# The join of the heads taken into the attention's block, in a two-layer kernel on one core

## The chip, the cores and the metric

The kernel runs on one core of one Trainium2 chip, in one launch. The metric is the device time of one execution in microseconds, the median of several runs. The engines of the core are TensorE (PE in the rows, PEld its weight loads), VectorE (DVE), ScalarE (ACT), GpSimd (POOL) and SyncE (SP), whose queue issues nearly all DMAs. Each runs its own queue of instructions in order and waits on semaphores.

## The reference

Four sequences (B = 4) of 1024 tokens with 128 features go through two layers with adaptive layer norm: a state-space scan and a mixture of experts, then an attention with a bias by distance and a block that holds a causal attention and a second mixture. The change touches the end of both attentions. In the reference these are:

```
# biased attention, 16 heads of 8
att = softmax(einsum('bhqd,bhkd->bhqk', q, k) * (1.0 / sqrt(HS)) + compute_bias(rel_emb, t, t))
o = einsum('bhqk,bhkd->bhqd', att, v)
o = transpose(o, (0, 2, 1, 3)).reshape(b, t, d)
x = x + ga * (o @ Wo.T)

# causal attention, 16 heads of 8
attn = softmax(where(causal, q @ k^T, neg))
ctx = (attn @ v) with the heads side by side
hidden = resid + (ctx @ o_w + o_b)
```

## The kernel before, in words

`attend` computes one attention, for all batches. It is called twice: from `biased_attention` (tag `ba_`, here "the first attention") and from `causal_sublayer` (tag `ca_`). Its work is cut into 16 units, numbered 0 to 15; unit u is batch u // 4 and a group of four heads, u % 4. A unit has 16 pieces of keys and queries in the first attention and 10 in the causal one, and two steps a piece: 32 and 20 steps a unit. The queries of a unit are taken in two halves of 512.

Before the exponentials of a half, the row maxima are needed. `ITEMS` lists the work on them: for each unit and half, "top turns" (TensorE multiplies queries by keys into one of two slots of PSUM banks 0 to 3, line 1129, and VectorE reduces them to maxima, line 1225), and then one transposition (line 1117), which VectorE reads out negated (line 1222). SP brings the negated maxima by four small DMAs into the operand `qop` (`largest`, line 1056), where they are one more row of the score product. The transposition of a half stands two items behind its last top turn, so the first two top turns of the next unit's first half come before that of this unit's second.

`plan()` spreads the items over the steps by a table of costs. TensorE's queue is, for each step: the two score matmuls (line 1155, into three banks that ScalarE empties with an exponential, line 1261), the items planned for the step, then half of the value product of the piece two pieces back (line 1174). At the first piece of a half TensorE waits for the maxima of that half (`mrow`). In the first attention, GpSimd multiplies the exponentials near the diagonal by the exponential of the bias (line 1307) before their value product; in the causal one it zeroes what lies beyond the diagonal (line 1297). When a half of a unit is done, ScalarE copies the sums out of PSUM (`copy_out`, line 1248) and SP stores them (`store`, line 1063) to DRAM, in `head_sums`: for each head eight rows of weighted values and a ninth with the sum of the weights.

VectorE ends with the items of unit 15, in both attentions well before ScalarE and TensorE end. In step 6 of unit 15, SP's `invert` loads the ninth rows of batches 0 to 2, waits until VectorE has inverted them (line 1234, behind all items), and writes them back.

`join_heads` is a block of its own behind the attention; no engine begins in it before all have ended the block ahead. It loads and inverts the weight sums of batch 3, and for each batch loads the weighted values (`num`) and, eight times over, the inverses (`den`), multiplies them (batch 0 on VectorE, line 1373, the others on GpSimd, line 1388), and multiplies the product by the output weights on TensorE (line 1399: 8 matmuls a batch, of two passes each in the trace). VectorE adds the result to `x` or `h` (line 1378) and takes the statistics of the next layer norm (`measure`, line 165). In the first attention the output weights are scaled by the gate first; in the causal one VectorE first adds the output bias to the whole of `h`.

## Time and profile before

| | |
|---|---|
| time, median of 3 runs | 2053.7 us (2053.7 to 2054.04) |
| the profiled execution, its own time | 2050.28 us |
| its span in the profile | 2048.6 us |
| busy: PE, DVE, ACT, POOL | 1669.4, 1526.2, 1175.5, 845.5 us (81, 75, 57, 41%) |
| mean granted TensorE clock | 0.91 |
| first attention: last copy out of PSUM ends | 1171.98 us |
| its join block: last statistics end | 1203.00 us |
| causal attention: last copy out of PSUM ends | 1722.79 us |
| its join block: last statistics end | 1751.21 us |

Busy time is a share of the whole span, over stages with different limits, so it does not tell what ends a stage. Times in rows are microseconds from the span's start. A time in brackets behind a row is how long the engine was idle before it, and the arrow says what ended that. The granted clock is a share of TensorE's full 2.4 GHz; 0.50 is 1.2 GHz.

### The profile page before, as it was taken

The page shows a single profiled execution, that of the slowest core. Times are in us where ns is not written, and L with a number is a line of the kernel's source. Part 1 is how long each engine was busy: PE and PEld are TensorE (multiplying, and loading weights), DVE is VectorE, ACT ScalarE, POOL GpSimd, SP SyncE. Part 2 cuts the span into 40 slices and gives each one's busy share as a digit, 9 for nine tenths or more (in the row PEclk, how much of TensorE's full clock was granted, in tenths as well). Part 3 has the DMA queues.
Part 4 walks back from the last instruction along what each step waited for, and adds up shares of the span by engine and source line. Part 5 has one row for each costly group of instructions (what it writes and reads, how often), then busy time and mean ns, then how long its engine had stood idle before and what let it go on. Part 6 is the DMA issues. An engine that isn't in the chain of part 4 may idle for free. (4 is left out here: it accounts for less than half of the span.)

```text
span 2048.6 us, 42003 instructions
## 1 busy us (share of the span) xinstructions
PE 1669.4 (81%) x15556; PEld 801.0 (39%) x15556; DVE 1526.2 (75%) x2697; ACT 1175.5 (57%) x2162; POOL 845.5 (41%) x1066
## 2 busy tenths in 40 slices
PE   5799999997899999999999727799999895501992
PEld 2666666664233333332333224233333332400771
DVE  4768788876899999999999377688888883650224
ACT  2322222225699898998988714487777775300332
POOL 1100000006488878878778525121212121175454
PEclk8789999998999999999999857699999998655996
DMA  2186000004111001001110035111111113111444
GB/s 81 63 136 92 0 0 0 0 0 143 34 21 37 20 22 37 20 22 30 27 22 5 20 90 154 34 34 32 36 39 39 39 24 93 53 47 53 137 134 144
DMA packets 96026, 103.06 MB, mean 50 GB/s; under 512 B 28289, under 2 KB 62801, under 8 KB 95345
## 3 DMA queue, kind: packets, MB, share of 16 engines
q1 hardware_dynamic: 91760, 92.33, 18.9%
q0 software_dynamic: 4096, 8.43, 1.2%
q8 instruction: 112, 1.84, 0.4%
q14 instruction: 58, 0.47, 0.1%
HBM read 63.65 MB, written 36.80 MB: 49 GB/s over the span
## 5 line engine op out<-in xcount | busy, mean ns | idle before, releaser
L1225 DVE TENSOR_REDUCE ba_at_top<-ps 128x2 f32<-128x1024 f32 x512 | 588.6, 1217 | 19.2 <-PE ps L1129 17.4
L1261 ACT ACTIVATE ba_at_ring<-ps 128x512 f32<-128x512 f32 x1024 | 556.8, 597 | 65.0 <-PE ps L1155 51.4
L1307 POOL TENSOR_TENSOR ba_at_ring<-ba_at_ring,rb_near 128x256 f32<-128x256 f32 (+2 forms) x640 | 482.3, 783 | 148.8 <-ACT ba_at_ring L1261 142.7
L1225 DVE TENSOR_REDUCE ca_at_top<-ps 128x2 f32<-128x1024 f32 (+3 forms) x384 | 348.7, 954 | 72.5 <-PE ps L1139 35.1
L1261 ACT ACTIVATE ca_at_ring<-ps 128x512 f32<-128x512 f32 (+1 forms) x640 | 318.7, 553 | 103.5 <-PE ps L1155 101.6
L1155 PE MATMUL ps<-qop,kop 49*128 49x512 bf16 (+3 forms) x1792 | 321.3, 367 | 37.2 <-DMA qop<-ca_at_negm 9.2
L1174 PE MATMUL ps<-ba_at_ring,ba_at_low 128*32 128x256 f32 (+1 forms) x4864 | 329.6, 358 | 12.7 <-ACT ba_at_osb L1248 9.9
L1129 PE MATMUL ps<-kop,qop 48*128 48x512 bf16 (+3 forms) x1792 | 313.9, 366 | 27.4 <-DVE ca_at_top L1225 10.0
L1297 POOL TENSOR_SCALAR_AFFINE_SELECT ca_at_ring<-ca_at_ring 128x512 f32<-128x512 f32 x128 | 79.7, 634 | 363.8 <-ACT ca_at_ring L1261 363.7
L520 ACT ACTIVATE gm_sg<-ps,gm_bias 128x512 f32<-128x512 f32 x128 | 87.9, 687 | 235.5 <-PE ps L460 235.5
L1155 PEld LDWEIGHTS ps<-qop,kop 49*128 49x128 bf16 x1792 | 81.4, 93 | 353.6 <-ACT ba_at_ring L1261 187.8
L1174 PE MATMUL ps<-ca_at_ring,ca_at_low 128*32 128x256 f32 (+1 forms) x2816 | 193.2, 356 | 13.2 <-issue 8.2
L1174 PEld LDWEIGHTS ps<-ba_at_ring,ba_at_low 128*32 128x32 f32 x4864 | 103.7, 108 | 170.5 <-issue 106.3
L604 DVE SCALAR_TENSOR_TENSOR gm_y<-ps,gm_w,gm_y 128x128 f32 (+1 forms) x512 | 144.0, 344 | 31.0 <-DVE gm_bef L377 16.9
L466 PEld LDWEIGHTS ps<-gm_w,gm_hc 128*128 128x128 f32 x1024 | 134.5, 192 | 62.6 <-issue 48.0
L652 POOL TENSOR_TENSOR gm_gated<-gm_y,row 128x512 f32 x8 | 10.1, 1265 | 350.9 <-DVE gm_y L604 350.9
L1129 PEld LDWEIGHTS ps<-kop,qop 48*128 48x128 bf16 x1792 | 95.4, 94 | 127.0 <-issue 41.6
L466 PE MATMUL ps<-gm_w,gm_hc 128*128 128x128 f32 x1024 | 135.4, 275 | 0.7 <-DVE gm_hc L592 0.7
L459 PE MATMUL ps<-hT,gm_w 128*128 (+1 forms) x256 | 133.9, 605 | 0.0
L460 PE MATMUL ps<-hT,gm_w 128*128 (+1 forms) x256 | 132.5, 599 | 0.0
L592 DVE SCALAR_TENSOR_TENSOR gm_hc<-ps,gm_bias,gm_sg 128x512 f32<-128x512 f32 x128 | 95.6, 747 | 44.6 <-ACT gm_sg L520 44.0
L1765 POOL DMA_INDIRECT expert_rows_out<-ex_eo,ex_to x64 | 61.3, 957 | 76.2 <-DVE ex_eo L1914 61.3
(316 smaller groups left out, 1724.6 us busy)
## 6 DMA issues: line engine op xcount, KB each, us to landing
cs_fc<-in_fc_w SPq DMA_DIRECT2D x32, 256.0 KB, 2.7
qk_parts<-ba_at_ring SPq DMA_DIRECT2D x24, 256.0 KB, 3.6
qop<-qk_parts SPq DMA_DIRECT2D x64, 96.0 KB
kop<-qk_parts SPq DMA_DIRECT2D x64, 96.0 KB
qk_parts<-ca_at_ring SPq DMA_DIRECT2D x24, 256.0 KB, 3.8
ex_xi<-expert_rows_in SPq DMA_DIRECT2D x16, 258.0 KB, 3.1
expert_rows_in<-gm_zero SPq DMA_DIRECT2D x1, 4096.0 KB
expert_rows_out<-gm_zero SPq DMA_DIRECT2D x1, 4096.0 KB
```

The lines of the kernel that those rows point to most:

```text
L459: nc.tensor.matmul(k.ps[:, A + e % 2, :], w1[:, e, :], k.hT[:, tok], start=True, stop=True)
L460: nc.tensor.matmul(k.ps[:, C + e % 2, :], w3[:, e, :], k.hT[:, tok], start=True, stop=True).then_inc(up, 1)
L466: ins = nc.tensor.matmul(k.ps[:, O + e % 2, j * P:(j + 1) * P], hc[:, e % 2, j * P:(j + 1) * P], w2[:, e, :], start=True, stop=True)
L520: nc.scalar.activation(sg[:, e % 2, :], k.ps[:, A + e % 2, :], ACT.Silu, bias=bias[:, 0, e:e + 1]).then_inc(silu, 1)
L592: nc.vector.scalar_tensor_tensor(hc[:, e % 2, :], k.ps[:, C + e % 2, :], bias[:, 1, e:e + 1], sg[:, e % 2, :], ALU.add, ALU.mult).then_inc ...
L604: ins = nc.vector.scalar_tensor_tensor(yt, k.ps[:, O + e % 2, j * P:(j + 1) * P], w[:, t, e], yt, ALU.mult, ALU.add)
L1129: ins = nc.tensor.matmul(k.ps[:, slot + s, 0:k1 - k0], qop[rows, g, pair, i * P:(i + 1) * P], kop[rows, g, pair, k0:k1], start=True, stop= ...
L1155: ins = nc.tensor.matmul(k.ps[:, B_BANK + bank_of(u, t + s), at:at + q1 - q0], kop[rows, g, pair, i * P:(i + 1) * P], qop[rows, g, pair, q ...
L1174: ins = nc.tensor.matmul(k.ps[32 * j:32 * j + 32, O_BANK, s0 - half * CH:s1 - half * CH], vs[:, u % 2, var, i, j, :], ring[:, ring_of(u, n ...
L1225: nc.vector.tensor_reduce(top[:, k0 // CH, half, :, pair, i % HB], k.ps[:, slot:slot + 2, 0:k1 - k0], AX.X, ALU.max).then_inc(a_read, 1)
L1261: nc.scalar.activation(ring[:, ring_of(u, n) * HG + t % HG, 0:width(n)], k.ps[:, B_BANK + bank_of(u, t), 0:width(n)], ACT.Exp).then_inc(ex ...
L1307: ins = nc.gpsimd.tensor_tensor(w, w, a.near[:, u % NG * HG + j, lo - (i - 1) * P:hi - (i - 1) * P], ALU.mult)
```

## The change

`join_heads` and its block are gone, and its work is in the block of `attend`, in five parts.

1. At step 8 of unit 13, SP waits for the stores of unit 12 and loads the output weights, the weight sums and the weighted values of batches 0 to 2. They lie in `hT` and in the operands' group 0, which no unit needs any more.
2. VectorE inverts the weight sums of batches 0 to 2 before the first item of unit 15 and not behind the last. Four steps after the step that holds that item (`OUT_STEP`), SP writes them back, waits for that write, and loads the inverses of batches 0 and 1, eight times over; those of batch 2 at step 6 of unit 15.
3. Behind its last item VectorE weighs batches 0 to 2, and in the causal attention adds the bias batch by batch.
4. TensorE multiplies batches 0 to 2 by the output weights in three "join turns" of eight matmuls, 4, 8 and 13 steps after the last planned item (`JOIN_STEPS`: steps 15, 19 and 24 of unit 15 in the first attention, 5, 9 and 14 in the causal one), in the slots of the top turns. VectorE adds them and takes their statistics.
5. Batch 3 follows behind the last store, its multiplication now on VectorE.

```diff
     STEPS, BEFORE_FIRST = plan()
+    last_step = max(s for s in range(len(STEPS)) if STEPS[s])
+    JOIN_STEPS = [last_step + 4, last_step + 8, last_step + 13]
+
+    OUT_STEP = min(s for s in range(len(STEPS)) for x in STEPS[s] if ITEMS[x][0] == NU - 1) + 4
+    first_of_last = min(x for x in range(len(ITEMS)) if ITEMS[x][0] == NU - 1)
...
-        few = a.low[:, 0:(B - 1) * P].rearrange("p (b q) -> p b q", b=B - 1)
+        spare = qop[:, 0, :, :].rearrange("p r n -> p (r n)").bitcast(F32)
+        wo = spare[:, 0:B * D].rearrange("p (b d) -> p b d", b=B)
+        few = spare[:, B * D:B * D + (B - 1) * P].rearrange("p (b q) -> p b q", b=B - 1)
+        num = k.hT[:].rearrange("p (b q) -> p b q", b=B)
+
+        den = [num[:, B - 1, :]] + [qop[:, g, :, :].rearrange("p r n -> p (r n)").bitcast(F32) for g in (1, 2, 1)]
...
+                def sums_in(b):
+
+                    sp.dma_start(few[:, b % (B - 1), :], weight_sums(a, b)).then_inc(few_in, 16)
+                    sp.dma_start(num[:, b, :], bass.AP(a.o.tensor, b * H * VA * L, [[VA * L, H], [L, HD], [1, L]])).then_inc(num_in[b], 16)
+
+                def sums_out(b):
+                    sp.dma_start(weight_sums(a, b), few[:, b % (B - 1), :]).then_inc(few_out, 16)
+
+                def spread(b):
+
+                    sp.wait_ge(few_out, (b + 1 if b == B - 1 else B - 1) * 16)
+                    sp.dma_start(den[b], bass.AP(a.o.tensor, b * H * VA * L + HD * L, [[VA * L, H], [0, HD], [1, L]])).then_inc(den_in[b], 16)
+
+                def early_sums(s):
+
+                    if s == (NU - 3) * NQ_ + (LAG + 2) * NPAIR:
+                        sp.wait_ge(pv_done, (NU - 3) * NP_)
+                        for half in range(2):
+                            sp.wait_ge(stored[half], (NU - 3) * HG * 16)
+                        sp.dma_start(wo, m_wo.unsqueeze(1).broadcast_to([P, B, D])).then_inc(wo_in, 16)
+                        for b in range(B - 1):
+                            sums_in(b)
+                    if s == OUT_STEP:
+                        sp.wait_ge(inverted, 1)
+                        for b in range(B - 1):
+                            sums_out(b)
+                        spread(0)
+                        sp.wait_ge(pv_done, (NU - 2) * NP_)
+                        spread(1)
+                    if s == (NU - 1) * NQ_ + (LAG + 1) * NPAIR:
+                        sp.wait_ge(pv_done, (NU - 1) * NP_)
+                        spread(2)
...
-                sp.wait_ge(few_out, (B - 1) * 16)
+                sp.wait_ge(num_ready, B - 1)
+                sums_in(B - 1)
+                sp.wait_ge(inverted, 2)
+                sums_out(B - 1)
+                spread(B - 1)
...
+                def join_turn(b):
+
+                    x = len(ITEMS) + b
+                    pe.wait_ge(num_ready, b + 1)
+                    pe.wait_ge(*((wo_in, 16) if a.causal else (wo_ready, 1)))
+                    pe.wait_ge(a_read, x - 1)
+                    for t in range(TB):
+                        ins = nc.tensor.matmul(k.ps[:, slot_of(x) + t // 4, (t % 4) * P:(t % 4 + 1) * P], num[:, b, t * P:(t + 1) * P],
+                                               wo[:, b, :], start=True, stop=True)
+                    ins.then_inc(a_filled, 1)
...
                             for x in STEPS[u * NQ_ + n * NPAIR + pair]:
                                 top_turn(x)
+                            if u * NQ_ + n * NPAIR + pair in JOIN_STEPS:
+                                join_turn(JOIN_STEPS.index(u * NQ_ + n * NPAIR + pair))
                             if owner >= 0 and value_parts(vn)[pair]:
                                 value_turn(owner, vn, pair)
...
+                join_turn(B - 1)
...
+                    if x == first_of_last:
+                        dve.wait_ge(few_in, (B - 1) * 16)
+                        nc.vector.reciprocal(few, few).then_inc(inverted, 1)
                     dve.wait_ge(a_filled, x + 1)
...
+                def weigh_sums(b):
+                    dve.wait_ge(num_in[b], 16)
+                    dve.wait_ge(den_in[b], 16)
+                    nc.vector.tensor_tensor(num[:, b, :], num[:, b, :], den[b], ALU.mult).then_inc(num_ready, 1)
+
+                def add_rows(b):
+
+                    x = len(ITEMS) + b
+                    rows = a.dst[:, b * TB:(b + 1) * TB, :]
+                    dve.wait_ge(a_filled, x + 1)
+                    if a.causal:
+                        dve.wait_ge(ob_added, b + 1)
+                    nc.vector.tensor_tensor(rows, rows, k.ps[:, slot_of(x):slot_of(x) + 2, :].rearrange("p s (t d) -> p (s t) d", d=D),
+                                            ALU.add).then_inc(a_read, 1)
+                    dve.wait_ge(a_read, x + 1)
+                    measure(nc, k, a.dst, range(b * TB, (b + 1) * TB))
...
+                dve.wait_ge(wo_in, 16)
+                if not a.causal:
+
+                    nc.vector.tensor_tensor(wo, wo, k.row[:, 1, :, :], ALU.mult).then_inc(wo_ready, 1)
+                weigh_sums(0)
+                add_bias(0)
+                weigh_sums(1)
+                add_bias(1)
+                add_rows(0)
+                weigh_sums(2)
+                add_bias(2)
+                add_bias(3)
+                add_rows(1)
+                add_rows(2)
+                dve.wait_ge(few_in, B * 16)
+                nc.vector.reciprocal(few[:, 0, :], few[:, 0, :]).then_inc(inverted, 1)
+                weigh_sums(3)
+                add_rows(3)
...
-def join_heads(nc, k, m, a, dst, before):
```

What stands in each queue, first VectorE's in the causal attention, around the change from unit 14 to 15. Before (1225 the reductions, 1222 the negated maxima, 1234 the inversion):

```order
L1225 TENSOR_REDUCE ca_at_top<-ps 128x2 x14
L1230 TENSOR_TENSOR ca_at_top<-ca_at_top 128x16
L1225 TENSOR_REDUCE ca_at_top<-ps 128x2 x2
L1222 TENSOR_SCALAR ca_at_negm<-ps 16x128
L1225 TENSOR_REDUCE ca_at_top<-ps 128x2 x8
L1222 TENSOR_SCALAR ca_at_negm<-ps 16x128
L1225 TENSOR_REDUCE ca_at_top<-ps 128x2 x14
L1230 TENSOR_TENSOR ca_at_top<-ca_at_top 128x16
L1222 TENSOR_SCALAR ca_at_negm<-ps 16x128
L1234 RECIPROCAL ca_at_low<-ca_at_low 128x384
```

The same place after (lines 1279, 1284, 1276 and 1269 are the same operations; 1290 weighs a batch, 1307 adds the bias):

```order
L1279 TENSOR_REDUCE ca_at_top<-ps 128x2 x14
L1284 TENSOR_TENSOR ca_at_top<-ca_at_top 128x16
L1269 RECIPROCAL qop<-qop 128x384
L1279 TENSOR_REDUCE ca_at_top<-ps 128x2 x2
L1276 TENSOR_SCALAR ca_at_negm<-ps 16x128
L1279 TENSOR_REDUCE ca_at_top<-ps 128x2 x8
L1276 TENSOR_SCALAR ca_at_negm<-ps 16x128
L1279 TENSOR_REDUCE ca_at_top<-ps 128x2 x14
L1284 TENSOR_TENSOR ca_at_top<-ca_at_top 128x16
L1276 TENSOR_SCALAR ca_at_negm<-ps 16x128
L1290 TENSOR_TENSOR hT<-hT 128x1024
L1307 TENSOR_TENSOR cs_h<-cs_h,cs_ob 128x1024
```

The inversion has moved from behind the last maxima to before the first reductions of unit 15, and so ahead of the second maxima of unit 14.

TensorE's queue in the causal attention, from step 4 of unit 15 on. Before (1155 scores, 1174 values):

```order
L1155 MATMUL ps<-qop,kop 128x256 x2
L1174 MATMUL ps<-ca_at_ring,ca_at_low 32x256 x4
L1155 MATMUL ps<-qop,kop 128x256 x2
L1174 MATMUL ps<-ca_at_ring,ca_at_low 32x256 x4
L1155 MATMUL ps<-qop,kop 128x512 x2
```

After (1192 scores, 1211 values, 1233 the join turn):

```order
L1192 MATMUL ps<-qop,kop 128x256 x2
L1211 MATMUL ps<-ca_at_ring,ca_at_low 32x256 x4
L1192 MATMUL ps<-qop,kop 128x256 x2
L1233 MATMUL ps<-qop,hT 128x128 x8
L1211 MATMUL ps<-ca_at_ring,ca_at_low 32x256 x4
L1192 MATMUL ps<-qop,kop 128x512 x2
```

The first join turn stands between the scores and the values of step 5; the other two stand likewise in steps 9 and 14.

SP's queue in the first attention, around the last maxima (1056 before, 1068 after). Before (1063 the stores, 1077 and 1080 the inversion's loads and writes):

```order
L1077 DMA ba_at_low<-head_sums 128x1x128 [waits ba_at_stored1,ba_at_stored0,ba_at_pv_done]
L1077 DMA ba_at_low<-head_sums 128x1x128 x2
L1080 DMA head_sums<-ba_at_low 16x8x128 [waits ba_at_inverted]
L1080 DMA head_sums<-ba_at_low 16x8x128 x2
L1056 DMA qop<-ba_at_negm 1x4x128 [waits ba_at_a_read]
L1056 DMA qop<-ba_at_negm 1x4x128 x3
```

After (1075 the stores, 1094 a load of the inverses):

```order
L1075 DMA head_sums<-ba_at_osb 9x512 [waits ba_at_o_copied]
L1075 DMA head_sums<-ba_at_osb 9x512 x3
L1094 DMA qop<-head_sums 128x1x1024 [waits ba_at_few_out,ba_at_pv_done]
L1068 DMA qop<-ba_at_negm 1x4x128 [waits ba_at_a_read]
L1068 DMA qop<-ba_at_negm 1x4x128 x3
```

The wait for the inversion and its three writes no longer stand ahead of the last maxima; one load of inverses does.

## Rows read from the trace of the kernel before

**Rows 1.** Busy time by stretch: us; each engine's busy us (instructions); TensorE clock; DMA share; GB/s.
```profile
1088.00:1127.00 39.00, 37.34 (x434) 12.13 (x434) 38.13 (x37) 35.31 (x66) 31.46 (x44) 1.00 0.03 5
...
1148.30:1153.00 4.70, 4.65 (x30) 0.92 (x30) 0.00 (x0) 3.07 (x6) 1.82 (x4) 0.50 0.00 0
...
1185.00:1190.00 5.00, 3.75 (x16) 3.49 (x16) 1.75 (x4) 0.00 (x0) 1.65 (x1) 0.50 1.05 254
...
1672.00:1698.00 26.00, 24.19 (x344) 9.79 (x340) 22.44 (x28) 20.79 (x42) 5.38 (x9) 1.00 0.04 8
...
1698.00:1700.00 2.00, 0.59 (x10) 0.18 (x6) 1.61 (x3) 1.08 (x2) 0.33 (x1) 1.00 0.00 0
```

**Rows 2.** Timeline, last unit, first attention: start, us, engine, line, operation, count, idle before.
```profile
1140.25 2.53 DVE L1234 RECIPROCAL ba_at_low<-ba_at_low 128x384 f32<-128x384 f32 x1
...
1144.71 2.57 SPq L1056 DMA_DIRECT2D qop<-ba_at_negm  x4
...
1148.35 0.61 PE L1155 MATMUL ps<-qop,kop 49*128 49x512 bf16 x2 [3.63 <-DMA qop<-ba_at_negm]
```

**Rows 3.** The same timeline, steps later in that unit that ScalarE paces.
```profile
1155.96 0.64 PE L1174 MATMUL ps<-ba_at_ring,ba_at_low 128*32 128x256 f32 x8
...
1156.72 0.39 PE L1155 MATMUL ps<-qop,kop 49*128 49x512 bf16 x2
...
1160.62 7.66 ACT L1261 ACTIVATE ba_at_ring<-ps 128x512 f32<-128x512 f32 x14 [0.21 <-PE ps L1155]
```

**Rows 4.** Timeline, end of the first attention and its join block.
```profile
1171.40 0.58 ACT L1248 COPY ba_at_osb<-ps 128x512 f32<-128x512 f32 x1 [3.13 <-PE ps L1174]
...
1174.98 0.60 SPq L1354 DMA_DIRECT2D ba_jo_few<-head_sums  x1
...
1177.30 0.95 DVE L1369 RECIPROCAL ba_jo_few<-ba_jo_few 128x128 f32<-128x128 f32 x1 [34.52 <-DMA ba_jo_few<-head_sums]
...
1185.43 3.75 PE L1399 MATMUL ps<-ba_jo_wo,ba_jo_num 128*128 128x128 f32 x16 [14.14 <-DVE ba_jo_num L1373]
...
1194.94 1.86 PEld L1399 LDWEIGHTS ps<-ba_jo_wo,ba_jo_num 128*128 128x128 f32 x16 [0.79 <-POOL ba_jo_num L1388]
...
1196.54 1.26 DVE L1378 TENSOR_TENSOR x_tok<-x_tok,ps 128x512 f32<-128x512 f32 x2
...
1201.36 1.64 DVE L165 BATCH_NORM_STATS2 stats<-x_tok 128x6 f32<-128x128 f32 x8
```

**Rows 5.** Timeline, end of the causal attention and its join block.
```profile
1722.21 0.58 ACT L1248 COPY ca_at_osb<-ps 128x512 f32<-128x512 f32 x1 [1.82 <-PE ps L1174]
...
1726.46 0.56 SPq L1354 DMA_DIRECT2D ca_jo_few<-head_sums  x1
...
1749.57 1.64 DVE L165 BATCH_NORM_STATS2 stats<-cs_h 128x6 f32<-128x128 f32 x8
```

**Rows 6.** DMA issues of both attentions' ends: count, KB each, median us to landing.
```profile
ba_jo_den<-head_sums SPq DMA_DIRECT2D x4, 512.0 KB, 8.7
...
ba_jo_wo<-in_ba_wo SPq DMA_DIRECT2D x1, 256.0 KB, 2.9
...
head_sums<-ba_at_low SPq DMA_DIRECT2D x3, 64.0 KB, 2.1
...
head_sums<-ca_at_low SPq DMA_DIRECT2D x3, 64.0 KB, 2.8
```

**Rows 7.** Timeline, causal attention, unit 14: TensorE's transposition of the row maxima.
```profile
1674.16 0.09 PEld L1117 LDWEIGHTS ps<-cst,ca_at_top 128*16 128x16 f32 x1 [0.36 <-DVE ca_at_top L1225]
```

**Rows 8.** VectorE's lines L1230 and L1488: ns least/median/most, first and last start.
```profile
L1230 DVE TENSOR_TENSOR ba_at_top<-ba_at_top x32: 174/657/830, 525.6 to 1138.9; 128x16 f32<-128x16 f32 x32
...
L1488 DVE TENSOR_TENSOR cs_h<-cs_h,row x6: 1224/1224/3252, 1208.4 to 1220.8; 128x1024 f32<-128x1024 f32 x6
```

**Rows 9.** Timeline of SP's queue, first attention, around unit 13's start.
```profile
1053.06 1.35 SPq L1063 DMA_DIRECT2D head_sums<-ba_at_osb  x4
...
1063.44 2.44 SPq L1056 DMA_DIRECT2D qop<-ba_at_negm  x4
```

96 lines of the change are left out of this document (14 added, 82 removed).

## The prediction

> **What bounds the kernel now.** First I read the busy time by stretch [rows 1]. In a whole unit of the first attention (39 us, 1088 to 1127) VectorE is busy 38.1 us: it is the bound, and all that is put into its queue ahead of the last unit moves the rest. In a unit of the causal attention (26 us) it is busy 22.4 and TensorE 24.2; neither is full, but they take turns. Then the timeline of the last unit of the first attention [rows 2, 3]: once the row maxima are done (1140.3) VectorE has no more scores to reduce, and ScalarE sets the pace with two exponentials a step, 7.66 us for 14 of them or 1.09 a step. Third the timeline of the end of each attention [rows 4, 5]. From the end of the last copy out of PSUM to the last statistics instruction of the join block, 1171.98 to 1203.00 is 31.0 us in the first, and 1722.79 to 1751.21 is 28.4 us in the second. In these 59 us nothing else runs: this is what the change is after.
>
> **What the change removes: the tails.** After it, only batch 3 is joined behind the attention, as a chain in which each link waits for the one before. Worked out from the end of the last copy out:
> - to the issue of the weight sums' load: 3.0 us in the first (1174.98), 3.7 in the second (1726.46) [rows 4, 5]. A block boundary goes out of it; the rows don't show it apart, and I take 0.3 us (bounds 0 and the 1.6 from the end of the stores' issue to the load): 2.7 and 3.4.
> - load to reciprocal: 1174.98 to 1177.30, 2.3.
> - reciprocal of 128 columns and its handover: 1.0.
> - writing it back: 2.1 and 2.8, the landing of 64 KB writes in the two attentions [rows 6].
> - the load of 512 KB of denominators. The trace has none that is alone. 256 KB take 2.9 us from issue to landing [rows 6], and 256 KB more at the 254 GB/s of the join's own loads [rows 1] 1.0 us: 3.9. Bounds: 2.9, and 8.7, the median of the four loads of this very kind, which shared the engines with up to six others; it is near the first that it has to be, since it goes alone.
> - the multiplication of 1024 columns on VectorE: 1.2 alone [rows 8], with its wait 1.3.
> - eight matmuls: 1185.43 to 1189.18 at half clock, since TensorE has idled before them as it did then: 3.75, with the wait 3.9.
> - one addition of 1024 columns from PSUM: 1.3 (two of 512 are 1.26).
> - eight statistics: 1.64, with the wait 1.7.
>
> Sum of the first: 2.7 + 2.3 + 1.0 + 2.1 + 3.9 + 1.3 + 3.9 + 1.3 + 1.7 = 20.2, against 31.0: 10.8 saved. Second: 3.4 and 2.8 in place of 2.7 and 2.1 make 21.6, against 28.4: 6.8 saved. Together 17.6. The bias of the causal attention (one long addition before) goes into VectorE's idle time inside the last unit and costs nothing there, since VectorE has no reductions left there.
>
> The Trainium skill (DMA: Bandwidth & Descriptors, "Anatomy of one DMA") gives a DMA about 2.0 us fixed and 436 GB/s for the rest, fitted for another issuing path; by that 512 KB would take 3.2 us, and each tail would be 0.7 us shorter. The trace's 2.9 us for 256 KB lies above the 2.6 of that rule, so the sum does not use it.
>
> **What it adds: the reciprocal in VectorE's stream.** The 384-column reciprocal took 2.53 us behind all reductions [rows 2]. Now it stands in front of the last unit's first reduction, ahead of the row maxima of unit 14, second half. VectorE has next to no idle time in a unit of the first attention [rows 1], so all 2.5 us move. In the causal attention VectorE has 3.6 us idle a unit, but TensorE's transposition of the maxima waits for VectorE's reads just there (1674.16) [rows 7], and all that TensorE does next is queued behind it: the scores shift by 2.5, ScalarE starves for it, and I see nothing behind that would catch it up. Bounds 0.5 to 2.5 each; I take 2.5.
>
> **The stall in the first attention.** SP waited in the old inversion for the reciprocal's end (1142.8) and then issued three writes, so the last row maxima, read just before the reciprocal began at 1140.25, were issued only at 1144.71, and TensorE idled 3.63 us, from 1144.72 to 1148.35 [rows 2]. This wait goes. What is late next: VectorE ends its maxima at 1142.8 (with the 2.5), then scales the weights (0.7) and multiplies batch 0 (1.3), so about 1144.9. TensorE ends the scores of step 15 at about 1146.6 (1144.72 less the values' 0.64, plus the 2.5), does the first join turn (1.86, below) and then the values, and comes to step 16 at about 1149.0. The maxima, issued at 1142.9, land 3.6 us later as they did then (1144.71 to 1148.35), at 1146.5, and are no longer what it waits for. So the first join turn and the reciprocal fill the old gap: 1149.0 against 1148.35, +0.6. The old gap also had a price behind it: the granted clock is 0.50 from 1148.3 to 1153.0 [rows 1], that is 1.2 GHz after the 3.6 us without work, and three steps took 4.7 us in place of three times 1.09. That gives back 1.4.
>
> **The join turns inside.** Eight matmuls at full clock take 1.86 us of weight loads back to back (1194.94) [rows 4]. In a step paced by ScalarE the values begin at 1155.96 and take 0.64, and the next score pair begins at 1156.72 [rows 3]: TensorE has 0.12 us a step to spare, and PSUM holds scores for little more than one step. So a turn starves ScalarE for 1.86 - 0.12 = 1.7. First attention, turns 1 and 2 (steps 19 and 24): 3.4; turn 0 is in the old gap. Causal: turn 0 at step 5 stands among 256-column pieces where ScalarE waits for TensorE anyway, 1.9; turns 1 and 2 (steps 9 and 14) 1.7 each: 5.3. Bounds 0.5 (if the turn falls into waits) to 3.75 (at half clock) each. The data are there in time by my count: the denominators of batch 2 are issued at step 6 of the last unit and needed at step 24 (14 in the causal attention), 18 steps or some 20 us later, against a landing of 4.
>
> **Two small costs, in the first attention.** VectorE's small `tensor_tensor` on two SBUF operands takes 657 ns in the median where GpSimd multiplies beside it, and 174 at its least; a 1024-column one took 3252 ns beside a GpSimd multiplication, in place of 1224 [rows 8]. The weighing of batches 0 to 2 and of the output weights is of this kind and runs beside GpSimd's multiplications by the bias, which TensorE's values wait for. I put 0.7 us on it (0 to 4). The Trainium skill (SBUF — State Buffer, "Who interferes with whom") says the same of the kind: two SBUF inputs take the read interface that VectorE shares with GpSimd for the whole instruction, and the other blocks. By that rule each of the four operations could also hold GpSimd up by its whole length. The loads of the first three batches (1.9 MB, some 7.6 us at 254 GB/s) start once the last stores of unit 12, issued from 1053.06 to 1054.4, have landed, so about 1056, and the row maxima of unit 13's second half are issued at 1063.44 [rows 9]; 0.3 us for what queues behind (0 to 5).
>
> **The sum.** First attention: +0.6 - 1.4 + 3.4 + 1.0 - 10.8 = -7.2. Causal: +2.5 + 5.3 - 6.8 = +1.0. Together -6.2 us. The profiled execution took 2050.28 us (span 2048.6 and 1.7 around it), so it would be 2044.1; the median of the runs shown is 2053.7, 3.4 above it, and I forecast 2047.5. A difference under 0.2% (4.1 us) can't be told from none here.
>
> **Rivals.**
> - *The turns are cheap.* TensorE hides them in its waits, so that they cost 0.5 each, and half of the two reciprocals is absorbed: 5 x 1.2 + 2.5 = 8.5 less, 2039.0. For it: TensorE is busy only 24.2 of 26 us a unit in the causal attention. Against: the 0.12 us a step of rows 3. Chance 0.14.
> - *The maxima queue behind the early loads.* All go through SP's queue: two bursts of 1 to 1.9 MB in each attention. If the maxima of unit 13 in the first attention wait for all of it, TensorE stands up to 5 us longer at step 16 there, with the rest as forecast: 2047.5 + 5 = 2052.5, no change that can be told. For it: SP issues seven transfers in a row ahead of them. Against: about seven microseconds lie between the first issue and the maxima. Chance 0.22.
> - *Slower: the clock falls.* If TensorE's 2.5 us wait for the reciprocal is enough to take the clock to 1.2 GHz, as the 3.6 us wait did, and the turns then run at half clock: the 1.4 isn't given back, each of two falls costs 1.4, and five turns cost 1.9 more each: -6.2 + 1.4 + 2.8 + 9.5 = +7.5, 2061.2. For it: [rows 1], 0.50 behind 3.6 us. Against: the clock was 1.00 from 1698 to 1700, where TensorE worked only 0.59 of 2 us. It decides from a wait of between 1.4 and 3.6 us. Chance 0.10.
> - *The change doesn't do what it says*: turn 2 waits for its denominators and the rest with it, so that the tail stays as it was but for batch 3's queueing: near 2053. Against: the 20 us above. Chance 0.04.
>
> **How the numbers follow.** The forecast has 0.50. Its own spread (reciprocal 0.5 to 2.5 twice, turns, denominators up to 2 us later twice) is about 5 us on either side, so a fifth of it lies above 2049.6. Faster by over 0.2%: 0.14 + 0.40 + 0.04 of the second rival = 0.58. Within: 0.10 of the forecast, 0.15 of the second rival and 0.04 of the fourth = 0.29. Slower: the third's 0.10 and 0.03 of the second, if it goes beyond its bound, 0.13. The range for 8 in 10 takes in the first rival's upper half and the second: 2039.5 to 2055.
>
> **What would show it.** Per step: the reciprocal of 384 columns between two reductions, with no idle on VectorE, and the units 14 and 15 later by 2.5 us; no wait of TensorE over 1 us at step 16 of the first attention's last unit, and a granted clock of 1.00 there; ScalarE's idle time before the exponentials behind each turn, 1.7 us; tails of 20.2 and 21.6 us from the last copy out to the last statistics. The forecast is wrong if the two tails together save under 14 us, if the turns starve ScalarE by over 2.5 us each, or if the granted clock falls at unit 14.

## The result, and the profile after

| | median, us | runs | ratio to before, 95% interval |
|---|---|---|---|
| before | 2053.8 | 20 | |
| changed kernel | 2048.1 | 20 | 0.9974 [0.9964, 0.9984] |
| changed kernel, measured again | 2048.3 | 12 | 0.9971 [0.9958, 0.9984] |

The change gains 0.26% to 0.29%, 5 to 6 us, against 6.2 forecast. The profiled execution took 2050.58 us (span 2048.9), 2.5 above its median; that of before took 2050.28, 3.5 below its own. The two spans (2048.6 and 2048.9) thus hardly differ, and the profiles have to be read stage by stage.

First the end of the first attention in the changed kernel, from the timeline (start us, us, engine, line, operation, count, idle before):

```profile
1175.85 0.58 ACT L1340 COPY ba_at_osb<-ps 128x512 f32<-128x512 f32 x1 [3.19 <-PE ps L1211]
...
1179.02 0.58 SPq L1085 DMA_DIRECT2D qop<-head_sums  x1
...
1181.29 0.95 DVE L1324 RECIPROCAL qop<-qop 128x128 f32<-128x128 f32 x1 [14.21 <-DMA qop<-head_sums]
1189.26 1.22 DVE L1290 TENSOR_TENSOR hT<-hT,qop 128x1024 f32<-128x1024 f32 x1 [7.02 <-DMA qop<-head_sums]
1194.22 1.22 DVE L1299 TENSOR_TENSOR x_tok<-x_tok,ps 128x1024 f32<-128x1024 f32 x1 [3.74 <-PE ps L1233]
1195.48 1.65 DVE L165 BATCH_NORM_STATS2 stats<-x_tok 128x6 f32<-128x128 f32 x8
```

Only batch 3's chain is left: from 1176.43 to 1197.13 it is 20.7 us, against 31.0 in [rows 4]. VectorE waits 14.2 us and then 7.0 us in it, and does 5.0 us of work. The causal tail, by the same instructions (last copy out at 1727.54, last statistics at 1747.79), is 21.3 against 28.4 in [rows 5].

In the last unit of the first attention the stall of [rows 2] is gone. The row maxima are issued as soon as VectorE has read them, and the first join turn stands where TensorE waited:

```profile
1144.40 0.28 DVE L1276 TENSOR_SCALAR ba_at_negm<-ps 16x128 bf16<-16x128 f32 x1 [0.45 <-PE ps L1154]
...
1144.71 2.44 SPq L1068 DMA_DIRECT2D qop<-ba_at_negm  x4
...
1148.43 2.05 PE L1233 MATMUL ps<-qop,hT 128*128 128x128 f32 x16
```

The busy time by stretch (us, each engine's busy us with instructions, clock, DMA share, GB/s) has the granted clock at 1.00 there, against 0.50 in [rows 1], and at 0.50 in a place where before had 1.00, the start of the causal attention's last unit:

```profile
1146.00:1151.00 5.00, 4.75 (x48) 2.58 (x48) 2.03 (x3) 3.63 (x7) 5.00 (x7) 1.00 0.00 1
...
1666.00:1669.00 3.00, 0.73 (x16) 0.47 (x12) 2.97 (x4) 1.34 (x3) 0.64 (x1) 0.89 0.01 3
1669.00:1677.00 8.00, 7.33 (x69) 2.97 (x71) 4.12 (x7) 2.89 (x7) 2.25 (x4) 0.50 0.12 28
```

That is where the new reciprocal stands:

```profile
1666.31 2.54 DVE L1269 RECIPROCAL qop<-qop 128x384 f32<-128x384 f32 x1
...
1669.19 0.38 PE L1154 MATMUL ps<-cst,ca_at_top 128*16 128x128 f32 x1 [2.46 <-DVE ca_at_top L1279]
...
1670.74 1.09 ACT L1353 ACTIVATE ca_at_ring<-ps 128x512 f32<-128x512 f32 x2 [3.40 <-PE ps L1192]
```

In [rows 7] the same transposition waited 0.36. Now TensorE waits 2.46 us for VectorE, and then works at half clock (1.2 GHz), 7.33 of 8 us. Against the profile of before, the work behind it is 5.9 us later than the work ahead of it (ahead of the wait it ran 7.25 us earlier than in before, behind it only 1.36).

**Two tables for all kernels.** Profiles of one kernel differ by a few us in stages that the edits don't touch, so I compare intervals within a profile. A is from VectorE's first negated row maxima after 1040 us (1043.62 in before, 1044.67 in the changed kernel) to the first operation behind the first attention's join (1204.2, 1198.3). B is from there to the same operation behind the causal attention's join (1751.5, 1750.5). The last three columns are the granted clock of a stretch, in us from the span's start: the first attention's reciprocal, the causal one's, and the end of the causal scores. The names of the kernels are explained with the experiments.

| kernel | median, us | A | B | 1100–1112 | 1655–1680 | 1688–1712 |
|---|---|---|---|---|---|---|
| before | 2053.8 | 160.6 | 547.3 | 1.00 | 1.00 | 1.00 |
| before again | one run | 161.5 | 556.6 | 1.00 | 1.00 | 0.79 |
| before, maxima free | 2050.6 | 156.3 | 556.3 | 1.00 | 1.00 | 0.72 |
| changed | 2048.1 | 153.6 | 552.2 | 1.00 | 0.80 | 0.93 |
| changed again | 2048.3 | 155.2 | 553.4 | 0.86 | 0.86 | 0.79 |
| loads later | 2047.9 | 154.1 | 552.9 | 0.86 | 0.80 | 0.93 |
| split, 10 items early | 2047.5 | 153.5 | 552.1 | 1.00 | 0.93 | 0.86 |
| 192 columns | 2042.2 | 153.9 | 548.8 | 1.00 | 1.00 | 0.79 |
| 3 columns | 2038.4 | 152.8 | 546.7 | 1.00 | 1.00 | 0.93 |
| turns behind | 2040.5 | 154.0 | 544.5 | 0.72 | 0.86 | 0.93 |
| both, split early | 2041.9 | 150.8 | 550.8 | 1.00 | 0.86 | 0.79 |
| both, split placed | 2036.9 | 150.9 | 540.7 | 1.00 | 1.00 | 0.93 |
| both, late reciprocal | 2037.4 | 152.6 | 544.0 | 1.00 | 1.00 | 0.72 |
| the same again | one run | 151.7 | 545.8 | 1.00 | 1.00 | 0.72 |

The second table is finer. Every profile has the same exponentials on ScalarE (1040 in the first attention, 656 in the causal one). Take the start of one less the start of the same one in the first profile of before: by how much this lag grows from one exponential to a later one is what that stretch costs, in us. The stretches end at the exponentials which in before start at 1059.75, 1079.95, 1111.92 and 1167.69 us, and at 1652.08, 1691.87 and 1720.02 us. They hold the maxima behind the early loads, the reciprocal, and the last unit of the first attention; then the reciprocal of the causal attention, and the rest of it (end of the scores, join turns).

| kernel | early loads | reciprocal | last unit | causal: reciprocal | causal: rest |
|---|---|---|---|---|---|
| before again | 0.0 | 0.0 | −0.5 | 0.6 | 3.9 |
| before, maxima free | 0.0 | −0.3 | −4.9 | 0.4 | 3.9 |
| changed | 1.3 | 2.0 | 0.0 | 5.9 | 6.7 |
| changed again | 1.0 | 3.6 | 0.0 | 4.9 | 8.5 |
| loads later | 0.0 | 3.7 | 0.0 | 6.1 | 6.7 |
| split, 10 items early | 1.0 | 2.1 | 0.0 | 4.6 | 7.2 |
| 192 columns | 2.5 | 0.8 | 0.0 | 1.3 | 8.6 |
| 3 columns | 2.0 | −0.2 | 0.0 | 0.0 | 6.7 |
| turns behind | 1.1 | 4.5 | −2.1 | 4.9 | 1.2 |
| both, split early | 0.0 | 2.1 | −2.1 | 6.7 | 2.9 |
| both, split placed | 1.2 | 1.3 | −2.2 | 0.9 | 1.2 |
| both, late reciprocal | 3.0 | 0.0 | −0.9 | 0.2 | 3.9 |
| the same again | 1.0 | 0.0 | 0.6 | 0.1 | 3.8 |

### The profile page after: what moved, and what is told of

The parts are those of the page before. It is cut to its first block and busy times, and to the rows that moved or that the text cites. A ratio compares the mean times of both kernels' runs of the same rounds, so it can differ in the third digit from the quotient of the medians.

```text
span 2048.9 us, 41993 instructions
## 1 busy us (share of the span) xinstructions
PE 1670.4 (82%) x15555; PEld 802.4 (39%) x15556; DVE 1533.4 (75%) x2698; ACT 1175.9 (57%) x2162; POOL 836.3 (41%) x1060
```

## The experiments

**The changed kernel again.** No edit.

> The changed kernel once more. If its gain is real it comes out at a ratio of about 0.997 to the kernel before (2047 to 2049 us against 2053.8). One thing to see besides: theory A holds that the reciprocal of 384 columns in the causal attention's last unit (2.5 us on VectorE, during which TensorE waits 2.5 us) is what takes TensorE's granted clock to 0.50 for the stretch 1669 to 1677 us, so it should fall there again in this run's profile. Rival B holds that the fall was an accident of the one profiled execution: then the clock stays at 1.00 there in most profiles and the stretch is 3 to 4 us shorter.

2048.3 us, 0.9971 [0.9958, 0.9984]. The clock fell again at the causal reciprocal, and in this profile also at the first attention's:

```profile
1100.00:1112.00 12.00, 8.95 (x81) 2.53 (x83) 10.30 (x10) 6.76 (x14) 7.25 (x14) 0.86 0.13 36
1655.00:1680.00 25.00, 21.37 (x270) 8.57 (x268) 19.93 (x24) 15.32 (x33) 5.38 (x9) 0.86 0.12 30
```

In the clock column 1655–1680 all four profiles with a 384-column reciprocal ahead of the last unit are below 1.00 (0.80, 0.86, 0.80, 0.86), behind a wait of TensorE of 2.46 us each time. So is each of the two whose first part comes too early (below), and none of the other eight. This fall belongs to the edit: theory A. In the first attention TensorE waits 1.99 us for the reciprocal in the first profile, and the clock stays up; in the other three with 384 columns it waits 2.62 or 2.63 us, and the clock falls. There the stretch costs 3.6 to 4.5 us instead of 2.0 (second table).

**A reciprocal of three columns.** The inversion of the other sums is left out.

```
-nc.vector.reciprocal(few, few)
+nc.vector.reciprocal(few[:, :, 0:1], few[:, :, 0:1])
```

> In both attentions the reciprocal in the stream is taken of one column for each of batches 0 to 2 instead of 128 (3 columns, about 0.1 us, instead of 384 and 2.5 us); the inversion of the other weight sums is left out, and everything else, the join turns included, stays. Theory A (the reciprocal costs 2.0 us in the first attention and 5.9 us in the causal one, where the wait that it makes also takes the clock down): about 7 to 8 us less than the changed kernel, near 2040.5 us (ratio to before 0.9935), and the granted clock stays at 1.00 where the reciprocal of the causal attention was. Rival B (the clock falls there by chance, and the reciprocal costs only its own 2.5 us twice at most): 4 to 5 us less, near 2043.5 us. Rival C (the reciprocal is covered by VectorE's slack): within 1 us of the changed kernel.

2038.4 us, 0.9926 [0.9908, 0.9944]: 9.9 us less than the changed kernel measured beside it. The clock reads 1.00 in the stretch, and TensorE's longest wait for VectorE's maxima there is 0.2 us:

```profile
1655.00:1680.00 25.00, 23.32 (x336) 9.67 (x334) 21.53 (x28) 19.81 (x41) 5.39 (x9) 1.00 0.25 63
```

B is 546.7 against 552.8 (the mean of 552.2, 553.4 and 552.9), 6.1 less, and A 1.5 less (152.8 against 154.3). In the second table the reciprocal's stretch costs nothing here, against 2.0 to 3.7 us in the first attention and 4.9 to 6.1 us in the causal one; together that is some 9 of the 9.9 us on average. Theory A, and if anything it was too low: an instruction of 2.5 us, once in each attention, costs more than the whole change gains.

**Half the columns.** `few[:, :, 0:64]` in the same place; the other half stays uninverted.

> The changed kernel with the reciprocal in the stream taken of 64 columns for each of batches 0 to 2 (192 instead of 384, about 1.3 us instead of 2.5 us on VectorE; the inversion of the other half is left out). It asks at which length the wait that it makes costs more than itself. With 384 columns TensorE waits 2.46 us in the causal attention and the granted clock falls to 0.50 behind it; with 3 columns it stays at 1.00, and the time is 9.9 us less. Theory A (the price has two parts, VectorE's own time, in proportion to the columns, and a fall of the clock that comes with the long wait only): the clock stays at 1.00 at 1667 to 1677 us, TensorE waits about 1.2 us, the interval between the two attentions' ends is near 549 us (552.2 with 384 columns, 546.7 with 3), and the time is near 2042 us. Rival B (a wait of about 1.2 us at this place takes the clock down as well): the clock reads 0.50 there, and the time is within 2 us of 2047.

2042.2 us, 0.9948 [0.9931, 0.9966]; B is 548.8, as theory A had it (549). The instruction takes 1.34 us, TensorE waits 1.26, and the clock stays up:

```profile
1664.96 1.34 DVE L1269 RECIPROCAL qop<-qop 128x192 f32<-128x192 f32 x1
...
1666.64 0.28 PE L1154 MATMUL ps<-cst,ca_at_top 128*16 128x128 f32 x1 [1.26 <-DVE ca_at_top L1279]
```

From 3 to 192 columns B grows by 2.1, from 192 to 384 by 4.0, at 1.2 us of VectorE's time each. The second table parts them better: over the causal reciprocal 0.0, 1.3 and 4.9 to 6.1 us for 3, 192 and 384 columns. The second half brings the fall of the clock with it. The medians (3.8 and 6.1) point the same way, but their intervals are too wide to part them.

**The join turns behind the last value turn.**

```
-if u * NQ_ + n * NPAIR + pair in JOIN_STEPS: join_turn(...)
...
-join_turn(B - 1)
+for b in range(B): join_turn(b)
```

VectorE weighs batches 0 to 2 in a row, adds the biases, and adds batches 1 and 2 behind batch 3's reciprocal.

> The reciprocal in the stream stays, but all three join turns of batches 0 to 2 (scaling, product with the output weights, bias) stand behind the last value turn of the attention, ahead of batch 3's own. In the changed kernel's profile the turns between value turns cost 3.4 us in the first attention and 6.7 us in the causal one (3.5 + 1.45 + 1.8, clock dips included), while the tail has idle time: TensorE and VectorE wait 7.0 us in front of batch 3's scaling in the first attention for the chain of its sums. Theory A (turns between value turns delay these by their whole price, and behind the last value turn they are hidden in that wait): 8 to 10 us less than the changed kernel, near 2039 us (ratio to before 0.993), tails of still about 21 us. Rival B (the work put in the tail queues ahead of the reciprocal of batch 3 and of its sum, each turn worth 2 to 3 us there; the turns were nearly free between the value turns): within 2 us of the changed kernel or slower, 2047 to 2052 us, tails of 25 us.

2040.5 us, 0.9935 [0.9915, 0.9955]: 7.8 less. The tails hardly grow, 21.0 and 21.9 us, because the turns fill waits that were there. Of the first attention's tail:

```profile
1174.74 1.22 DVE L1298 TENSOR_TENSOR x_tok<-x_tok,ps 128x1024 f32<-128x1024 f32 x1 [26.91 <-PE ps L1233]
...
1178.23 0.95 DVE L1318 RECIPROCAL qop<-qop 128x128 f32<-128x128 f32 x1 [0.59 <-DMA qop<-head_sums]
...
1186.42 1.23 DVE L1289 TENSOR_TENSOR hT<-hT,qop 128x1024 f32<-128x1024 f32 x1 [1.68 <-DMA qop<-head_sums]
```

The waits of 14.21 and 7.02 us are 0.59 and 1.68 here. Theory A's mechanism, with a gain just under its 8 to 10 us. By the second table the turns cost 2.1 us in the first attention (last unit, 0.0 against −2.1) and 5.5 in the causal one (6.7 against 1.2, of profiles with the same short fall of the clock). A is only 0.3 less, because in this profile the clock fell behind the reciprocal for longer (0.72), and its stretch costs 4.5 us. There is a second fall at step 16, where turn 0 no longer covers a wait for GpSimd:

```profile
1150.62 0.64 PE L1211 MATMUL ps<-ba_at_ring,ba_at_low 128*32 128x256 f32 x8 [1.79 <-POOL ba_at_ring L1395]
...
1151.69 1.08 PE L1211 MATMUL ps<-ba_at_ring,ba_at_low 128*32 128x256 f32 x8
```

GpSimd is late because one of its multiplications took 3.31 us beside VectorE's weighings, which themselves took their usual 1.2 us each. The same multiplication took 2.17 us in the changed kernel and 0.73 in the kernel before with its maxima free, which weighs nothing there. From the changed kernel:

```profile
1145.97 2.17 POOL L1399 TENSOR_TENSOR ba_at_ring<-ba_at_ring,rb_near 128x256 f32<-128x256 f32 x1 [2.05 <-ACT ba_at_ring L1353]
```

This fits the forecast, which had turn 0 of the first attention nearly free where it was.

**The early loads later.** These are the output weights, three loads of weight sums and three of weighted values. The expectation below names them loosely.

```
+LOAD_STEP = max((NU - 3) * NQ_ + (LAG + 2) * NPAIR, <the step behind unit 13's second maxima>)
-if s == (NU - 3) * NQ_ + (LAG + 2) * NPAIR:
+if s == LOAD_STEP:
```

> The seven loads of the join's weights, biases and residual parts are issued behind unit 13's second half of maxima instead of ahead of them. Theory A (in the first attention these loads on the same queue hold the maxima up, TensorE waits 1.45 us there, and the next block's start is about 1.3 us later for it): 1 to 1.5 us less than the changed kernel, near 2047.0 us, and no wait of TensorE for the negated maxima at about 1070 us. Rival B (the offset there was noise, or the loads only move the delay to unit 14): within 0.4 us of the changed kernel.

2047.9 us, 0.9970 [0.9958, 0.9982]. The wait for the negated maxima (1.45 and 1.20 us in the two profiles of the changed kernel) is gone, and so is its cost in the second table (1.3 and 1.0 us there, 0.0 here). So theory A's mechanism is shown at its place. In the whole time, 1.3 us is less than the interval can tell: the median is 0.3 us less, which is rival B's number, and A is 154.1, between 153.6 and 155.2.

**The reciprocal in three, the first of them early.**

```
+SPLIT_AT = [first item of unit 15 - d for d in (10, 5, 0)]
-if x == first_of_last: ... reciprocal(few, few)
+if x in SPLIT_AT: ... reciprocal(few[:, e, :], few[:, e, :])
```

> The reciprocal of 384 columns in the stream is split into three of 128 (0.9 us each, 2.7 us together), placed 10 and 5 VectorE items ahead of the old place and at it; the join turns stay between the value turns as in the changed kernel. The one-column reciprocal has already shown that the whole reciprocal is worth 9.9 us. Theory A (a wait of 2.5 us at one place takes the clock down, waits of under 1 us don't, and part of each short one is taken up by the buffers ahead): the clock stays at 1.00 in the causal attention's last unit, and the time is 4 to 6 us below the changed kernel, near 2043.5 us. Rival B (what counts is VectorE's time, 2.5 us at either attention, in one piece or in three): within 1 us of the changed kernel, 2047.5 to 2049 us, the clock falling in the causal attention all the same or the time lost without it.

2047.5 us, 0.9967 [0.9954, 0.9980]: 0.7 us less than the changed kernel, rival B's number. But the trace shows another reason than rival B's:

```profile
1655.68 0.95 DVE L1272 RECIPROCAL qop<-qop 128x128 f32<-128x128 f32 x1 [2.31 <-DMA qop<-head_sums]
```

and in the busy time by stretch:

```profile
1660.00:1663.00 3.00, 3.00 (x28) 1.08 (x28) 2.40 (x4) 1.21 (x3) 0.00 (x0) 0.50 0.00 0
```

In the causal attention the first part stood ahead of its data. VectorE waited 2.3 us for them, TensorE waited 1.76 us for VectorE, and the clock fell behind that; the stretch costs 4.6 us. The other two parts (1662.04 and 1668.79) left it at 1.00.

**Both edits together, with this split.**

> The three short reciprocals in the stream together with the join turns behind the last value turn. Theory A (the split is worth 4 to 6 us and the turns 7.8, which add up): 2035 to 2037 us, slower than the kernel with the reciprocal behind the scores by what the three short ones still cost (3 to 5 us). Rival B (the split brings nothing): near 2040.5 us.

2041.9 us, 0.9938 [0.9923, 0.9953]: rival B's number again. TensorE waits 2.83 us at the same place, the clock falls (0.86), and the stretch costs 6.7 us. So neither kernel tests short reciprocals that wait for no data.

**Both, with the parts 6 and 3 items ahead of the old place and 3 behind it.**

> Three reciprocals of 128 columns in the stream, now 6 and 3 VectorE items ahead of the old place and 3 behind it, so that none of them comes before the sums have landed (the split 10 items ahead waited 2.3 us for them in the causal attention, and the clock fell behind that wait), and the join turns behind the last value turn. Theory A (short reciprocals that wait for no data leave the clock up in the causal attention and cost at most their own 0.9 us each): against 2040.5 us with the one reciprocal of 384 in its place and 2041.9 us with the badly placed split, near 2036 us, the clock at 1.00 in unit 15's first 20 us. Rival B (only VectorE's time counts): 2040 to 2041 us.

2036.9 us, 0.9929 [0.9904, 0.9955]. The clock is 1.00 over the causal reciprocals, and no wait of TensorE there is over 0.6 us:

```profile
1655.00:1680.00 25.00, 22.66 (x323) 9.13 (x320) 22.56 (x28) 19.34 (x39) 5.18 (x9) 1.00 0.23 58
```

B is 540.7, the least of all kernels, 3.8 below the same kernel with one long reciprocal. Over the causal reciprocal the second table has 0.9 us against 4.9, over that of the first attention 1.3 against 4.5. The same 2.8 us of VectorE's time cost less in pieces: theory A by the trace. By the medians alone (3.6 us less, intervals that overlap) it is likely, not shown, and the profiled execution of this kernel was the fastest of its six.

**The kernel before with its maxima free.** The old wait for the inversion and its writes go behind the last maxima; nothing else.

> The kernel before, with one edit: SyncE's wait for the first reciprocal and its writes stand behind the last maxima's transfer instead of ahead of it, so that TensorE's wait of 3.6 us in the first attention is gone, and nothing else of the change is made (tails stay at about 31 and 28 us). Theory A: 3.6 us of wait and about 1.4 us that the clock's fall costs behind it, near 2048.8 us (ratio 0.9976): this edit alone would be worth about as much as the whole change, whose other gains (tails, 17.3 us) are eaten by what it adds. Rival B (the stall's clock fall costs nothing, or the wait only moves to the tail, where the writes now come later): 2050.5 to 2053.8 us.

2050.6 us, 0.9983 [0.9969, 0.9997]. The wait of 3.6 us is gone, the clock reads 1.00 from 1144 to 1153, and the last copy out (1165.70) comes 122.6 us after A's start (1043.10) instead of 127.8 (1171.40 less 1043.62): 5.2 saved inside the attention, where 3.6 and 1.4 were expected. The tail gives 0.9 back, so A is 4.3 shorter than 160.6. The trace shows theory A's mechanism, but its time was 2048.8; the 2050.6 measured is at the edge of rival B's range. By the medians (3.4 us of 5.6) this edit alone has more than half of the change's gain; its interval, 0.6 to 6.4 us, is too wide to hold that for certain.

**Both edits, with the reciprocal behind the last scores.**

```
-OUT_STEP = <first step with items of unit 15> + 4
+OUT_STEP = max(last_step + 1, (NU - 1) * NQ_ + LAG * NPAIR + 1)
```

> Both costs taken out at once: the reciprocal of batches 0 to 2 stands behind VectorE's last score item, its writes and spreads behind the last maxima, and all join turns behind the last value turn. With the turns alone moved the time was 2040.5 us, with the reciprocal alone made small 2038.4 us, against 2048.2 us for the changed kernel. Theory A (the two costs are apart and add up, and the chain of sums, about 12 us long, still ends before the last value turn): 2048.2 - 7.8 - 9.9 = 2030.5 us, tails of about 21 us, no fall of the clock in the causal attention's unit 15 at the reciprocal's old place. Rival B (the late chain is not over when the turns want it, or the reciprocal behind the scores now delays VectorE's evictions of the value turns and takes the clock down there): 2034 to 2040 us, tails above 23 us or a wait of TensorE of over 2 us near the value turns.

2037.4 us, 0.9915 [0.9899, 0.9932]: level with the placed split as the fastest, 16.5 us under before, but 7 above theory A. Rival B's number, with two losses in the trace. The late chain brings the weighing to where GpSimd multiplies:

```profile
1153.34 10.80 POOL L1392 TENSOR_TENSOR ba_at_ring<-ba_at_ring,rb_near 128x384 f32<-128x384 f32 x8 [2.60 <-ACT ba_at_ring L1346]
...
1153.42 2.00 DVE L1284 TENSOR_TENSOR hT<-hT 128x1024 f32<-128x1024 f32 x1 [7.27 <-DMA hT<-head_sums]
...
1160.30 0.65 PE L1209 MATMUL ps<-ba_at_ring,ba_at_low 128*32 128x128 f32 x16 [3.27 <-POOL ba_at_ring L1392]
```

Eight multiplications take 10.8 us where, in the kernel with the free maxima, four take 3.87; VectorE's three weighings take 2.00, 1.59 and 1.55 instead of 1.21; TensorE waits 3.3 us. The Trainium skill (SBUF — State Buffer, "Who interferes with whom") names this pair: VectorE's instruction with two SBUF inputs against one of GpSimd that reads SBUF. Here the trace agrees, and both sides pay. The second loss is the clock at the end of the causal scores: 0.72, and 3.9 us in the last column of the second table, where the two other kernels without turns there and with one short fall have 1.2. The maxima that queue behind the early loads cost 3.0 us more in this profile, but 1.0 in the second one of this kernel.

**Before again, and this kernel again.**

> The kernel before once more, for its profile alone. At the end of the causal attention's scores TensorE waits 1.7 us for VectorE's last four reductions in every kernel; the granted clock behind that wait stayed at 1.00 in the one profile of the kernel before, and read 0.50 for 8 to 14 us in those of the kernel with the free maxima and of the kernel with the late reciprocal. Theory A (this fall is a toss of each execution, and no part of what the edits do): it is as likely as not here too; if it comes, the stretch behind it reads 0.50 to 0.6 for 8 us or more and the attention ends 3 to 5 us later than in the first profile. Rival B (the fall comes from the edits): the clock stays at 1.00 there again.

> The kernel with the late reciprocal and the turns behind the last value turn once more, for its profile. The same question as for the kernel before: theory A: the clock's fall at the end of the causal attention's scores is a toss, and in a profile without it the interval between the two attentions' ends is near 539 us instead of 544.0, the span near 2032 us; rival B: it falls again at 1688 to 1690 us, in the same way.

The kernel before took 2060.7 us in this execution, and B is 556.6 instead of 547.3. TensorE waits 1.41 us for VectorE's last reductions at the same place in both profiles of it (the expectation says 1.7; it is 1.40 or 1.41 in all fourteen). Behind the wait, in the second profile:

```profile
1700.42 0.27 PE L1117 MATMUL ps<-cst,ca_at_top 128*16 128x128 f32 x1 [1.41 <-DVE ca_at_top L1230]
1700.62 1.08 PE L1174 MATMUL ps<-ca_at_ring,ca_at_low 128*32 128x128 f32 x16
```

The clock over the 12 us behind it (the last number but two), in that profile:

```profile
1700.00:1712.00 12.00, 10.41 (x101) 3.36 (x101) 2.41 (x4) 7.01 (x16) 2.50 (x4) 0.57 0.09 24
```

and in the first:

```profile
1700.00:1712.00 12.00, 9.10 (x129) 3.21 (x128) 2.83 (x2) 10.21 (x22) 2.16 (x4) 1.00 0.10 24
```

One program, one wait, and the clock fell in one execution and not in the other. The fall costs 3.9 us (second table), and the last copy out of PSUM comes 4.7 us later after B's start (523.3 against 518.6). The rest of the 9.3 us in B is something else, the old join block: 33.0 us against 28.4, because GpSimd waited longer for its loads before the multiplications of the last two batches. In the first profile and in the second:

```profile
1741.60 2.35 POOL L1388 TENSOR_TENSOR ca_jo_num<-ca_jo_num,ca_jo_den 128x1024 f32<-128x1024 f32 x1 [0.76 <-DMA ca_jo_num<-head_sums]
...
1749.21 2.35 POOL L1388 TENSOR_TENSOR ca_jo_num<-ca_jo_num,ca_jo_den 128x1024 f32<-128x1024 f32 x1 [2.61 <-DMA ca_jo_num<-head_sums]
```

In the clock column 1688–1712 13 of 14 profiles are below 1.00, but they are of two kinds. In eight the clock falls within 2.5 us of the end of this wait and is down for 7 to 14 us in all. In the other five (changed, loads later, 3 columns, turns behind, both with the split placed) it stays up for some 4 us and falls only behind a second, short wait of 0.73 us, for 3.4 us, as here in the changed kernel:

```profile
1698.40:1702.40 4.00, 2.58 (x47) 1.14 (x48) 3.67 (x5) 2.77 (x6) 0.98 (x2) 1.00 0.02 5
1702.40:1705.80 3.40, 3.40 (x20) 2.37 (x21) 1.14 (x2) 1.10 (x4) 2.84 (x3) 0.51 0.29 51
```

The one profile with neither is the one that the prediction was made from. Both kinds are found with and without the change, so the fall is no consequence of it; how often each comes in a given kernel, the runs don't settle. The late-reciprocal kernel fell both times (0.72, 0.72), so the profile without a fall, which theory A spoke of, did not come; B stayed near 545.

## Why the prediction was right

The total came out right in part by luck: one term was less than half of what it cost, another gained more than forecast, and they nearly cancel.

- **Tails, 20.2 and 21.6 us.** Measured 20.7 and 21.3: right. Link by link, the last load took 4.7 us from issue to the multiplication instead of 3.9, and the multiplication, matmuls and addition 0.3 us less than their terms; the rest is within 0.2. Against the first profile of before that saves 17.4 us, with 17.6 forecast. But the old tails vary (table below), and against their average it is 22.
- **First attention, −7.2.** A is 154.3 on average (153.6, 155.2, 154.1) against 161.05 (160.6, 161.5): −6.7. The last copy out came 3.4 us later in the first profile, against 3.6 forecast. Its parts were a little off. The reciprocal cost 2.0 us where the clock stayed up and 3.6 to 3.7 where it fell, and the maxima behind the early loads 1.0 to 1.3 instead of 0.3. The collision with GpSimd, 0.7, did happen, on GpSimd's side: 2.17 us instead of 0.73 for one multiplication, while VectorE's weighings of batches 0 and 1 ran at 1.21 us (batch 2's took 1.37). The first join turn covers it.
- **The stall's price, 3.6 and 1.4.** The edit of before alone saved 5.2 inside the attention: right. In the second profile of before the price was 0.5 less.
- **The reciprocal in the causal attention, +2.5.** This is the step that failed. It costs 4.9 to 6.1 us (second table; B is 6.1 less with three columns), since the clock falls to 0.50 behind TensorE's wait of 2.46 us. The prediction had that as its third rival and gave it 0.10, and one of its own tests of failure, a fall of the clock at unit 14, came true. The reason given against it was that the clock was 1.00 from 1698 to 1700 [rows 1], where TensorE worked 0.59 of 2 us, and from this it took that only waits of 1.4 to 3.6 us are in doubt. But the 2.5 us of the reciprocal lie inside those bounds, so the reason did not speak against it. And that row is of the one profile in which the clock stayed up; behind the same wait it is 0.57 in the second profile of before.
- **Turns, 1.7 to 1.9 each.** In the causal attention 3.5, 1.45 and 1.8 in the first profile, read from how much later the copies and exponentials behind each come. In the first of these the clock dips (TensorE's 16 records take 3.10 us from 1703.66, against 2.05 in the first attention), and the two kernels without turns that have the same dip lose 1.2 us by it, so the turns themselves cost 5.5 against 5.3 forecast. The 3.5 also met the prediction's test of over 2.5 us for a turn. Moving all turns saved 7.8 us.
- **Why the sum held all the same.** These are the intervals from B's start to the last copy out of the causal attention, and the tails from there to the last statistics:

| profile | B's start to last copy out | causal tail | first tail |
|---|---|---|---|
| before | 518.6 | 28.4 | 31.0 |
| before again | 523.3 | 33.0 | 32.4 |
| before, maxima free | 521.7 | 34.3 | 32.0 |
| changed | 529.8 | 21.3 | 20.7 |
| changed again | 531.5 | 20.8 | 20.9 |
| loads later | 531.0 | 20.9 | 20.8 |

On average the causal attention grew by 9.6 us up to the last copy (forecast 7.8), and its tail shrank by 10.9 (forecast 6.8). The first operation behind the new tail comes 0.8 us later after it than behind the old, which leaves −0.6 for B, against +1.0. Against the first profile of before alone, B was 4.9 longer (552.2 against 547.3). That profile had neither the fall of the clock at the end of the scores nor the long waits of the old join block, and the prediction took it for the rule; it also left out the new kernel's fall behind the reciprocal. The errors have opposite signs. The step that adds 3.4 us from the profiled run to the median carried the first of them over without naming it. Three profiles of each kind are few, and those of the old kind ran 3.5 us under, 6.9 and 4.5 us over their medians, so these averages are rough.

- **The rivals.** "The turns are cheap" is refuted, "the maxima queue behind the early loads" came true in kind (1.2 to 1.4 us of wait) and not in size (5). "The clock falls" happened in the causal attention each time and in the first in three of four profiles, while the turns did not all run at half clock. VectorE waited for inverses only in the tails, so the fourth did not happen.

## What to carry to other kernels

A change can be right in every stage it was made for and still give most of it back through one instruction: here the tails gave 17 to 22 us, and a reciprocal of 2.5 us, once in each attention's stream, took 10 of them. Ask of any long instruction on an engine that feeds TensorE how long TensorE then stands still, count the half-clock stretch behind it, and cut it in pieces, each placed after its data are sure to be there. Put added matmuls where the trace shows a wait that is there anyway, behind the last product here. And before a single profile is used as an argument that the clock does not fall at a place, or that a stage has a certain length, look at a second one.

## What was not expected of the hardware

- The same program, with the same wait of 1.41 us, had the granted clock at 1.00 over the next 12 us in one execution and at 0.57 in another, which cost 3.9 us. The old join block alone varied from 28.4 to 34.3 us in three profiles, by GpSimd's waits for loads. The runs of the kernel before spread from 2041.9 to 2059.9 us within one set of 16.
- The granted clock fell to 0.50 during or behind all eight waits of TensorE for VectorE of 2.46 to 2.83 us in the two attentions. It stayed at 1.00 behind one of 1.99 us and one of 1.26, fell behind one of 1.76, and did either behind those of 1.41. So the length of the wait alone does not tell.
- The reciprocal is dear by the column: 2.54, 1.34, 0.95 and 0.17 us for 384, 192, 128 and 3 columns, so 6.2 ns a column and some 0.15 us beside, where an addition of 1024 columns takes 1.22 us, under 1.2 ns a column.
- VectorE at 1.21 us a weighing can hold up GpSimd alone: one multiplication there took 3.31 us instead of 0.73.
- 512 KB loaded alone were ready 4.7 us after the issue (1184.59 to 1189.26), against 3.9 put together from a 256 KB load and a bandwidth.
